# Mixer tables of a ViT layer: which table lies in PSUM, and which engine reduces the angles

**Profile.** The page is one execution under the profiler, slowest core; times in us unless marked ns, Lnnn a source line. Parts: engine busy times, 40 slices in busy tenths (PEclk is TensorE's granted clock), DMA queues, the critical chain, the costliest instruction groups (busy, mean ns, idle before and its releaser), DMA issues. The chain is left out here.

```text
span 1816.2 us, 33017 instructions
## 1 busy us (share of the span) xinstructions
PE 1656.9 (91%) x11552; PEld 1408.4 (78%) x11552; DVE 790.3 (44%) x2378; ACT 757.3 (42%) x2054; POOL 662.0 (36%) x895
## 2 busy tenths in 40 slices
PE   1888699999999999999999959999999999999998
PEld 1888678778888778888778847888888888888887
DVE  8995356655556655556655543111111121111111
ACT  5761254554555554555554543232232323232321
POOL 2884244444454444445444439620201011111110
PEclk9999799999999999999999988999999999999999
DMA  1352112222122222122222124210101020101000
GB/s 52 118 157 86 44 45 61 63 67 66 40 58 61 64 66 67 40 59 61 63 65 68 39 63 153 92 69 0 69 0 69 0 69 0 69 3 66 15 31 23
DMA packets 101410, 104.69 MB, mean 58 GB/s; under 512 B 17056, under 2 KB 75296, under 8 KB 101280
## 3 DMA queue, kind: packets, MB, share of 16 engines
q1 hardware_dynamic: 81856, 88.15, 15.7%
q10 hardware_dynamic: 19424, 14.88, 2.8%
HBM read 44.24 MB, written 33.55 MB: 43 GB/s over the span
## 5 line engine op out<-in xcount | busy, mean ns | idle before, releaser
L1182 DVE TENSOR_TENSOR g_lo<-g_raw,g_hi 128x512 fp32r<-128x512 f32 x128 | 98.8, 772 | 547.2 <-ACT g_hi L1174 547.2
L1171 ACT ACTIVATE g_raw<-up_bank,b 128x512 f32<-128x512 f32 x128 | 88.1, 688 | 500.6 <-PE up_bank L1202 500.6
L943 PE MATMUL shared<-xt_hi,whi 128*128 128x256 f32 x896 | 265.7, 297 | 2.2 <-DVE xt_lo L890 1.5
L814 ACT ACTIVATE probs<-probs,neg_max 128x128 f32<-128x128 f32 (+1 forms) x512 | 227.4, 446 | 88.2 <-DVE neg_max L919 85.5
L728 POOL TENSOR_SCALAR probs<-probs,recips 128x128 f32<-128x128 f32 (+1 forms) x512 | 209.3, 424 | 133.2 <-DVE recips L924 133.2
L945 PE MATMUL shared<-xt_hi,wlo 128*128 128x256 f32 x896 | 250.1, 279 | 0.0
L944 PE MATMUL shared<-xt_lo,whi 128*128 128x256 f32 x896 | 249.9, 279 | 0.0
L1200 PE MATMUL up_bank<-x_hi,up_hi 128*128 128x512 f32 x512 | 203.6, 398 | 12.4 <-POOL up_lo L1151 11.6
L1201 PE MATMUL up_bank<-x_lo,up_hi 128*128 128x512 f32 x512 | 203.1, 397 | 0.0
L1213 PE MATMUL out_bank<-down_lo,g_hi 128*128 128x512 f32 x512 | 202.4, 395 | 0.0
L1214 PE MATMUL out_bank<-down_hi,g_lo 128*128 128x512 f32 x512 | 202.3, 395 | 0.0
(11 more groups left out here) (164 smaller groups left out, 3096.3 us busy)
## 6 DMA issues: line engine op xcount, KB each, us to landing
q_t<-q_cos SPq DMA_DIRECT2D x512, 32.0 KB, 1.9
mixed<-ystage SPq DMA_DIRECT2D x32, 256.0 KB, 2.3
h_sb<-mixed ACTq DMA_DIRECT2D x32, 256.0 KB, 3.3
q_t<-q_nope SPq DMA_DIRECT2D x256, 32.0 KB, 1.9
h_dram<-h_sb SPq DMA_DIRECT2D x16, 512.0 KB, 2.8
x_dram<-x_t SPq DMA_DIRECT2D x16, 512.0 KB, 3.4
x_raw<-x_dram SPq DMA_DIRECT2D x32, 256.0 KB, 5.7
res<-h_dram SPq DMA_DIRECT2D x8, 1024.0 KB, 5.6
```

Source lines behind the costliest of these rows:

```text
L814: ins = act.activation(probs[:, n % RING, cols], probs[:, n % RING, cols], ACT.Exp, bias=neg_max[:, n, t:t + 1], scale=-1.0, accum_out=sum ...
L943: pe.matmul(out, lh, rh, start=n == 0, stop=False)
```

**Starting point.**

| what | value |
|---|---|
| median of 3 runs | 1818.61 us (1816.27 to 1818.83) |
| the profiled execution: its time, its span | 1817.95 us, 1816.2 us |
| TensorE busy over the span | 1656.9 us (91%) |
| VectorE, ScalarE, GpSimd busy | 790.3, 757.3, 662.0 us |
| TensorE idle in front of the mixer's matmuls (line 499) | 56.6 us |

**Task.**

```python
dt = jnp.exp(log_dt)
Cc = C[..., 0] + 1j * C[..., 1]
w = -jnp.exp(log_w_real) + 1j * w_imag
dtA = w * dt[:, None]
K = dtA[:, :, None] * jnp.arange(L)          # 256 tokens x 64 modes x 512 positions
Cm = Cc * (jnp.exp(dtA) - 1.0) / w
K = jnp.einsum('chn,hnl->chl', Cm, jnp.exp(K))
return 2 * K.real
...
h = h + attention(_layernorm(h))
h = h + feed_forward(_layernorm(h))
```

**Patch.**

`vj_a`, the real j table, moves to PSUM; `pre`, the real p table, moves from PSUM to SBUF; the magnitudes of p move to PSUM. The angles of the j table, which GpSimd reduced after block 0 of each chunk, are reduced by VectorE ahead of those of p. In the first three chunks GpSimd makes two weight remainders instead of three, after blocks 1 and 2; the last chunk makes four, one after each block. ScalarE's high parts are renumbered to match.

```diff
-        vj_a = sb("vj_a", [P, 2, HC, NJ])
+        pre = sb("pre", [P, 2, HC, NI])
...
-        mag = sb("mag", [P, total])
+        mag_j = sb("mag_j", [P, HC, NJ])
+        mag_a = sb("mag_a", [P, HC, NA])
...
-        pre = [ctx.enter_context(nc.psum_tensor(f"pre{i}", [P, HC, NI], F32)) for i in range(2)]
+        vj_a = [ctx.enter_context(nc.psum_tensor(f"vj_a{i}", [P, HC, NJ], F32)) for i in range(2)]
+        mag_p = ctx.enter_context(nc.psum_tensor("mag_p", [P, HC, NI], F32))
+        mag = {"j": mag_j, "p": mag_p, "a": mag_a}
...
# gpsimd
-            def angles(chunk, name):
-                t, r = group(turn, name), group(tab_a, name)
...
-                if n % NB == 0 and n + NB < NBLK:
-                    angles(n // NB + 1, "j")
-                if n % NB and low < NW:
+                if n // NB == NCH - 1 or n % NB in (1, 2):
                     low_part(low)
                     low += 1
...
# scalar
-                high_parts([3 * chunk])
+                high_parts([2 * chunk])
...
                 move_out(first + 1, 0)
-                high_parts([3 * chunk + 1])
+                high_parts([2 * chunk + 1])
                 move_out(first + 1, 1)
-                high_parts([3 * chunk + 2])
+                high_parts([] if more else [2 * chunk + 2])
                 move_out(first + 2, 0)
+                high_parts([] if more else [2 * chunk + 3])
                 move_out(first + 2, 1)
...
# vector
-                    dve.tensor_tensor(vj_a[:, b], ta, m, ALU.mult)
+                    dve.tensor_tensor(vj_a[b][:], ta, m, ALU.mult)
...
-                    dve.tensor_tensor(pre[b][:], ta, m, ALU.mult)
+                    dve.tensor_tensor(pre[:, b], ta, m, ALU.mult)
...
                 products(chunk * NB)
                 if more:
+                    reduce_angles(chunk + 1, "j")
                     reduce_angles(chunk + 1, "p")
```

More of the change, by code:

```diff
@@ L153, in token_mixer @@
         whi_ready, wlo_ready = sem("whi_ready"), sem("wlo_ready")
-        steps_ready, step_turn, half_ready, pool_chain = map(sem, ("steps_ready", "step_turn", "half_ready", "pool_chain"))
+        steps_ready, step_turn, half_ready = map(sem, ("steps_ready", "step_turn", "half_ready"))
         exps_ready, angle_ready, abs_ready, abs_read, trig_ready = (
@@ L266, in magnitudes @@
                 x = dre[:, chunk * HC:(chunk + 1) * HC]
-                table = group(mag, name)
+                table = mag[name][:]
                 for e, power in enumerate(EXPS[name]):
@@ L415, in scale_tables @@
                 b = chunk % 2
-                ta, tb, m = group(tab_a, name), group(tab_b, name), group(mag, name)
+                ta, tb, m = group(tab_a, name), group(tab_b, name), mag[name][:]
                 dve.wait_ge(exps_ready[name], chunk + 1)
@@ L452, in products @@
                     vt1[:, b].rearrange("q h (i j) -> q h i j", i=NI),
-                    pre[c][:, h0:h0 + HB, :].unsqueeze(3).to_broadcast([P, HB, NI, NJ]),
-                    vj_a[:, c, h0:h0 + HB, :].unsqueeze(2).to_broadcast([P, HB, NI, NJ]),
+                    pre[:, c, h0:h0 + HB, :].unsqueeze(3).to_broadcast([P, HB, NI, NJ]),
+                    vj_a[c][:, h0:h0 + HB, :].unsqueeze(2).to_broadcast([P, HB, NI, NJ]),
                     ALU.mult).then_inc(vt1_ready, 1)
```

**Predicted.** VectorE was taken to bound the mixer's first three chunks (busy 35.48 of 36.00 us), TensorE the last. Plus 15 us there and a 4.4 us last-chunk bubble made plus 19: 1838 us, range 1828 to 1845.

**Outcome.** The kernel now needs 0.65% more time.

The change made the kernel slower: 1830.36 us (median of 5 runs, 1822.38 to 1831.64) against 1816.27 us (1813.82 to 1818.83) for the kernel before, a ratio of 1.0065 with a 95% interval of 1.0041 to 1.009.

What follows compares the result with a forecast made beforehand.

Steps and rivals of the forecast that it cites:

- one bubble of 4.4 us: Last chunk: GpSimd's second remainder, ahead of block 2's vt2, needs a ScalarE copy queued late; TensorE waits about 4.4 us.
- take turns, whole instruction by whole instruction: Mixer: VectorE and GpSimd instructions with both sources in SBUF alternate; pim's product takes 1.22 us alone, 2.29 beside GpSimd.
- The removed waits: First three chunks, VectorE: waits beside GpSimd that the change removes, some 7.5 us per chunk.
- two of the four: Removed VectorE waits per chunk: pim's product 1.1 us, and the a table about 2.6 us.
- The other two: Removed VectorE waits per chunk: the a angles' about 2.4 us, and GpSimd's j angles beside the p angles 1.4 us.
- All six angle instructions on VectorE meet a GpSimd instruction: First three chunks: each VectorE angle instruction meets a long GpSimd vt2 or remainder, costing 9.4 us per chunk.
- 1.3 at the j table: First three chunks: the j table's scaling on VectorE meets GpSimd's last remainder, some 1.3 us.
- net 5 us a chunk: First three chunks: removed waits against added j angle work and new waits, about plus 5 us each, 15 in three.
- The other side, 1808 us: GpSimd's vt2 yields to short angle instructions costing only 4.4 us; about 5 us per chunk won, 1808 us; faster 0.08.

**Why the prediction came out on the right side with two wrong sizes.**

The forecast was 1838 us, 19 us over the 1818.61 us that the kernel before then had: 15 us in the first three chunks and 4.4 in the last. Measured was 1830.36 against 1816.27 us, 14 slower.

**The main cause is the last chunk.** The change gives it four weight remainders on GpSimd instead of one, three of them in front of the next block's vt2 product, and two of these wait for a high part that ScalarE makes only after it has copied out a half that TensorE has just finished. TensorE waits 1.4 and 4.8 us for vt2 and runs the two blocks behind the second wait at a granted clock of 0.84 to 0.87: the chunk takes 42.4 to 43.5 us instead of 34.4, and in the trace of an execution of 1829 us that is 9.0 of the 11.1 us by which attention starts later. With these remainders one block later and nothing else changed, the chunk took 34.2 us and the kernel 1820.18 us. The new schedule put alone into the kernel before brought the same two waits, 1.1 and 4.8 us. The shares of the causes do not add up: giving the j angles back to GpSimd took back 13 us, moving the last chunk's remainders 10, of 14. "Main" says where the time lies against the kernel before; what the move of the j angles costs is in the last but one point below.

- *The last chunk loses one bubble of 4.4 us.* The mechanism was right and this wait measured 4.8. The term was too small because two things beside it were left out: the first remainder too waits for its high part (1.4 us), and TensorE's granted clock is lower after the long wait (two blocks in 16.3 and 16.8 us in the two traces, instead of 14.2). Together these make 8.3 and 8.8 us; the chunk grew by 8.0 and 9.0. TensorE's delay from the chunks ahead adds nothing: the last copy-out of the chunk's first block starts 12.7 and 13.2 us after the chunk's first vt1, against 13.5 before, where that block's matmuls had a granted clock of 0.77.
- *VectorE and GpSimd take turns, whole instruction by whole instruction, where all sources lie in SBUF.* Right: an angle product alone takes 1.22 us and up to 2.98 beside GpSimd, and the pim product fell from 2.29 to 1.22 us once its magnitudes came from PSUM. The Trainium skill, in "SBUF — State Buffer", section "SBUF: two separate sides", calls the port pair that the two engines share an exclusive lock held for the whole instruction, against VectorE instructions with two SBUF inputs or in a two-port mode; the trace agrees, the one-source tensor_scalar included (0.69 us alone, 2.33 beside GpSimd).
- *The removed waits are worth 7.5 us a chunk.* Right for two of the four: pim and the a table were put at 3.7 us together, and the change without the move of the j angles took 31.9 us a chunk instead of 35.4. Of these 3.5 us the schedule of remainders alone gave 2.0 (33.4 us; the second and third of the a table's slow instructions fell from 1.49 and 1.39 us to 0.41 and 0.43) and the places in PSUM the other 1.5. The other two were put too high. GpSimd's j angles cost the p angles 0.9 us before (1.56, 1.00 and 1.50 us against 1.22, 0.69 and 1.23 alone), not 1.4. Of the a angles' 2.4 us the second chunk won only 0.7, since the first of them still took 2.15 us, where it takes 0.42 alone.
- *All six angle instructions on VectorE meet a GpSimd instruction, 9.4 us a chunk, plus 1.3 at the j table; net 5 us a chunk, 15 in three.* This is the step that failed. In the trace of its fastest execution (1822 us) the six (three for the j table, three for p) waited 4.9, 3.3 and 4.4 us in the three chunks (their lengths of 9.8, 8.2 and 9.3 us less 4.9 alone), the j table did not wait, and the chunks changed by +1.2, -0.2 and -0.3 us; in the other trace they sum to +2.1. The step took GpSimd to be free when the angles begin. But block 1's matmuls come late, so TensorE then runs four blocks back to back (31.1 us from 54.0), and vt2 of the next chunk finds its buffer taken: in the second chunk it began 6.3 us after the chunk's first vt1 instead of 3.9, when GpSimd was done with the vt2 before it, and the j angles ran free. The delay that the angles cause keeps GpSimd away from the next ones. With the old schedule of remainders put back, VectorE's chunk is longer, TensorE catches up, and the forecast meeting appears in full: six angle instructions in 13.5 us, a TensorE wait of 10.7 us, chunks of 41 us, 1829.17 us in all. It stood once more in the third chunk of the trace with the last chunk's remainders moved (13.6 us for the six, a chunk of 38.9), so it is a matter of when GpSimd starts and the changed kernel mostly escapes it.
- *So the j angles on VectorE looked harmless in the sum, and were not.* They ate the 3.5 us a chunk that the rest of the change won. Back on GpSimd they gave 1817.08 us, the time of the kernel before, last chunk's loss included. Against the kernel before the first three chunks come out near even, and that is why the last chunk decides.
- *The other side, 1808 us, if vt2 yields to the short instructions.* It does not: the angles, 4.9 us alone (the forecast had 4.4), took 8.2 to 9.8 us.

The two wrong sizes, 15 us for about 2 and 4.4 for 9, partly cancel; that 1838 lies so near to 1830 is luck. What stays open: the traced executions explain 11 us, the medians stand 14 apart, and no run has both repairs, the j angles back on GpSimd and the last remainders one block later.

**What to carry to other kernels.**

Before work is moved to the end of a pipeline, follow the in-order queue it joins: a filler that waits for a late producer holds back what stands behind it, and in the last chunk such fillers of 2.5 us each cost 9 us. When two engines take turns, delaying one of them may only move the meeting: with vt2 held back until the angles were done, six VectorE instructions ran free, five others took their place, and the chunk stayed at 35.6 us. What made a chunk shorter here was an operand in PSUM (1.5 us a chunk) or one piece of GpSimd work less (2.0 us). A collision estimated from the old trace needs the new start times of both sides, buffers included, since a late consumer can keep them apart.

**What the runs showed of the hardware that was not expected.**

The same instructions in the first three chunks settle differently from one execution to the next. The changed kernel's third chunk took 35.1 and 36.7 us in two traces, and 38.9 in the kernel that differs from it only behind that chunk. How fine the margin is shows in the third chunk: the last of the j instructions started 0.03 us ahead of GpSimd's vt2 in one trace (112.79 against 112.82) and took 0.69 us; in the other it started 0.07 us behind (112.39 against 112.32) and took 2.43.

The first block of matmuls, after 39.6 us in which TensorE had done nothing, takes 8.6 to 9.7 us in the eight traces, against 7.21 for a later block; the granted clock shown is 1.00 for both, so no row here says what slows it. So the moment at which TensorE frees a vt2 buffer, which decides what meets, is not fixed by the program alone: counted from the first vt1, the third block's vt2 began after 13.4 and 13.2 us in two executions of the same kernel.
